# Two x tiles loaded earlier, and four pieces of work moved in the order of issue, in a gated cross-attention layer with a mixture of low-rank experts

### Which function is being tuned?

```python
def layer(x, ctx):
    feat = rmsnorm(ctx, fn_w)                                    # 4 x 64 x 1024
    Q = rmsnorm(layernorm(x) @ Wq + bq, qn_w)
    K = rmsnorm(feat @ Wk + bk, kn_w)
    x = x + tanh(g_x) * (softmax(Q @ K.T / 32) @ feat)
    z = layernorm(x)
    base = z @ W_base.T + b_base
    w = relu(softmax(z @ W_gate.T) - sigmoid(z @ W_thr + b_thr) / 8)
    w = w / where(sum(w) == 0, 1, sum(w))                        # 8 experts of rank 16
    moe = 2 * einsum("nr,ne,eor->no", z @ A, w, B)
    return x + tanh(g_f) * (base + moe)
```

### What was edited?

Tiles 6 and 7 of x get semaphores of their own and are loaded by a new stage, `load_x67`, in the list behind the third `t_load` of the first phase; the loads tied to the statistics of tiles 4 and 5 are left out. `shares` and `fn_low` of the batch before stand ahead of `z` and `zh` of the next batch at j = 2, no longer behind them. `bias` of tile 1 stands behind `y` of the last batch and column block 7, no longer ahead of it. The second half of the split of B22 stands behind its first half, one product of the first pair earlier. For the pairs 2 to 4 of the last phase, `stat` of the next pair's second tile stands behind product 2, no longer behind product 1.

```diff
+        ld_xe = [sem(f"ld_xe{i}") for i in range(NXA)]
...
-                 ("t_load", "T2"), ("wq", 5), ("split", "K5", 0), ("g", 0, 4), ("wq", 6), ("g", 0, 5), ("k", 5),
+                 ("t_load", "T2"), ("load_x67",), ("wq", 5), ("split", "K5", 0), ("g", 0, 4), ("wq", 6), ("g", 0, 5), ("k", 5),
...
-                              7: [("zt", 0, "a21"), ("bias", 1)]}.get(j, [])
+                              7: [("zt", 0, "a21")]}.get(j, [])
                 first.append(("y", b, j))
+                if (b, j) == (B - 1, 7):
+                    first.append(("bias", 1))
...
+                if b > 0 and j == 2:
+                    first += [("shares", b - 1), ("fn_low", b - 1)]
...
-                    first += {0: [("tops", b - 1)], 1: [("norms", b - 1), ("fn_split", b - 1), ("weights", b - 1)], 2: [("shares", b - 1), ("fn_low", b - 1)],
+                    first += {0: [("tops", b - 1)], 1: [("norms", b - 1), ("fn_split", b - 1), ("weights", b - 1)],
...
-                             1: [("attend", t1)] * attends + [("xn", t0), ("stat", t1)],
+                             1: [("attend", t1)] * attends + [("xn", t0)] + [("stat", t1)] * (attends or p == PLAIN),
+                             2: [("stat", t1)] * (not attends and p > PLAIN),
...
-                extra = {0: [("weights", 3), ("chosen", 0), ("stat", 3), ("hd", 0, 1), ("gates", 1), ("shares", 3), ("split", "B22", 0), ("fn_norm", 3),
-                             ("chosen", 1)],
-                         1: [("mt", 0), ("split", "B22", 1)],
+                extra = {0: [("weights", 3), ("chosen", 0), ("stat", 3), ("hd", 0, 1), ("gates", 1), ("shares", 3), ("split", "B22", 0), ("split", "B22", 1),
+                             ("fn_norm", 3), ("chosen", 1)],
+                         1: [("mt", 0)],
...
-                if stage == "x_stat" and i[0] + NXA < NT:
+                if stage == "load_x67":
+                    for t in range(EARLY, LATE):
+                        sp.dma_start(x_slot(t)[:, :], x[t * P:(t + 1) * P, :]).then_inc(ld_xe[t % NXA], 16)
+                elif stage == "x_stat" and i[0] + NXA < NT and not EARLY <= i[0] + NXA < LATE:
...
-                    dve.wait_ge(ld_x[t % NXA], 16 * (t // NXA + 1))
+                    if EARLY <= t < LATE:
+                        dve.wait_ge(ld_xe[t % NXA], 16)
+                    else:
+                        dve.wait_ge(ld_x[t % NXA], 16 * (t // NXA + (t < LATE)))
```

### Where does the old version spend its time?

How to read it: one execution, slowest core, us unless ns; L and a number is a source line. 1 busy time by engine, 2 the same in 40 slices (tenths; PEclk the granted TensorE clock), 3 DMA queues, 4 the chain that set the end, 5 groups by cost and what they waited for, 6 DMA issues and landing times.

```text
span 473.6 us, 6945 instructions
## 1 busy us (share of the span) xinstructions
PE 468.0 (99%) x2481; PEld 399.3 (84%) x2481; DVE 361.7 (76%) x750; ACT 173.8 (37%) x349; POOL 119.8 (25%) x107
## 2 busy tenths in 40 slices
PE   8999999999999999999999999999999999999997
PEld 7898999998887888888888888878888888888886
DVE  1687996588888978879987888968777678877733
ACT  5847532332224305226334625342241421414300
POOL 0020511002344253345242406031230502205000
PEclk9999999999999999999999999999999999999999
DMA  8993129958576378576379640221405032050202
GB/s 320 412 408 118 76 90 389 405 183 286 197 246 248 133 252 283 193 292 229 141 273 419 277 144 36 81 98 46 133 1 175 4 89 90 2 177 1 89 1 89
DMA packets 22114, 84.40 MB, mean 178 GB/s; under 512 B 2624, under 2 KB 3904, under 8 KB 19264
## 3 DMA queue, kind: packets, MB, share of 16 engines
q1 hardware_dynamic: 21792, 83.81, 48.2%
q10 hardware_dynamic: 288, 0.15, 0.1%
HBM read 61.93 MB, written 22.02 MB: 177 GB/s over the span
## 4 chain that ended last, share of the span: by engine, by line
PE 78%; DVE 8%; DMA 8%; issue 3%; ACT 1%; POOL 1%; SPq 0%; DVEq 0%; ACTq 0%
PE bank L769 10%; PE bank L773 10%; PE bank L771 10%; PE bank L649 6%; PE bank L685 5%; PE bank L687 5%; PE bank L686 5%; PE bank L530 4%; PE bank L742 4%; DMA xst<-x_dram 3%; DMA T_low<-t_low_T 2%; DMA xz<-xt_dram 2%; DMA out_dram<-xs 2%; PE bank L599 2%; DVE wl_B L1438 1%
## 5 line engine op out<-in xcount | busy, mean ns | idle before, releaser
L1554 POOL TENSOR_TENSOR small<-small,tiny 128x1 f32<-128x1 f32 (+2 forms) x25 | 23.6, 942 | 167.1 <-DVE small L1183 137.9
L1534 DVE SCALAR_TENSOR_TENSOR xs<-bank,tiny,xs 128x512 f32<-128x512 f32 (+1 forms) x61 | 43.3, 739 | 20.6 <-PE bank L773 14.9
L685 PE MATMUL bank<-xth,gram 128*128 128x512 f32 x144 | 57.3, 398 | 0.0
L687 PE MATMUL bank<-xtl,gram 128*128 128x512 f32 x144 | 56.3, 391 | 0.0
L686 PE MATMUL bank<-xth,gram 128*128 128x512 f32 x144 | 56.1, 390 | 0.0
L769 PE MATMUL bank<-wh_B,zh 128*128 128x512 f32 x116 | 47.0, 405 | 0.1
L769 PE MATMUL bank<-wh_T,zh 128*128 128x512 f32 (+1 forms) x116 | 46.6, 402 | 0.0
L1582 POOL TENSOR_TENSOR sq_sum<-sq_sum,sq 128x512 f32<-128x512 f32 x24 | 32.0, 1333 | 56.5 <-DVE sq L1362 56.5
L773 PE MATMUL bank<-wh_B,zl 128*128 128x512 f32 x116 | 45.6, 393 | 0.0
L771 PE MATMUL bank<-wl_B,zh 128*128 128x512 f32 x116 | 45.4, 391 | 0.0
L773 PE MATMUL bank<-wh_T,zl 128*128 128x512 f32 (+1 forms) x116 | 44.7, 386 | 0.0
(11 more groups left out here) (200 smaller groups left out, 1133.2 us busy)
## 6 DMA issues: line engine op xcount, KB each, us to landing
xst<-x_dram SPq DMA_DIRECT2D x16, 512.0 KB, 4.4
xz<-xt_dram SPq DMA_DIRECT2D x16, 512.0 KB, 7.6
out_dram<-xs SPq DMA_DIRECT2D x14, 512.0 KB, 2.7
xa<-x_dram SPq DMA_DIRECT2D x12, 512.0 KB, 3.4
x<-xa SPq DMA_DIRECT2D x12, 512.0 KB, 3.0
xs<-x SPq DMA_DIRECT2D x12, 512.0 KB, 4.0
wq_raw<-wq_dram SPq DMA_DIRECT2D x8, 512.0 KB, 13.8
t_raw_T<-wb_dram SPq DMA_DIRECT2D x4, 1024.0 KB, 16.7
```

Of the source, the lines that this page charges most:

```text
L685: pe.matmul(acc[:, :], gram[:, g, 0, :], xth[b % 2][:, r, :], start=r == ROWS[j][0], stop=False)
L687: done = pe.matmul(acc[:, :], gram[:, g, 0, :], xtl[b % 2][:, r, :], start=False, stop=r == ROWS[j][-1])
L1534: dve.scalar_tensor_tensor(out=xs[slot][:, cols], in0=bank[n_bank][:, 0:hi - lo], scalar=tg[:, 1:2], in1=xs[slot][:, cols], op0=ALU.mult, ...
```

### How fast was the old version?

| | |
|---|---|
| time, median of 3 (lowest to highest) | 473.64 us (473.56 to 474.06) |
| span of the profiled execution | 473.6 us |
| PE (TensorE) busy | 468.0 us, 99% |
| DVE (VectorE) busy | 361.7 us, 76% |
| ACT (ScalarE) busy | 173.8 us, 37% |
| POOL (GpSimd) busy | 119.8 us, 25% |
| granted TensorE clock | 9 (tenths, 90% or more) in all 40 slices |
| 16 DMA engines | 84.40 MB, mean 178 GB/s |

### What happened to the run time?

About level: a run takes 0.3% less time than it did.

The kernel after takes 472.67 us (median of 15 runs, 472.15 to 473.25) beside 473.92 us before (15 runs, 473.31 to 475.82): a ratio of 0.997, 95% interval 0.996 to 0.998, so 1.25 us less. The forecast was 472.1 us.

The account below looks back on a forecast made before the run. TensorE was taken to bound the kernel, so only its pauses could be won: 1.3 us listed plus 4 x 0.16 hidden gives 1.9 us, of which 1.5 was taken, for 472.1 us, range 471.3 to 473.2.

Parts of the forecast that it names:

- only its pauses can be won: Whole kernel: TensorE is busy 468.0 of 473.6 us and no matrix product goes away, so the gain must come from its pauses.
- the shares, set first, use VectorE's idle time: Ahead of the transposes of px: shares fill VectorE's 0.60 us wait for the next batch's transposed x; 0.6 us won.
- a bias addition of 2.46 us on GpSimd delays the last sum of squares: TensorE's pause behind sq_sum, the last sum of squares: moving the bias addition behind that sum wins 0.3 us.
- the hidden part: In each of four pauses, some 0.16 us drawn as busy because products are drawn longer than their spacing; added as 4 x 0.16.
- the pauses in the product of Wq with the keys and behind mtl: TensorE's pauses from VectorE standing for x tile 7 and from statistics waiting for a tile's load; 0.2 us each.
- the early load uses idle transfer time to spare VectorE: Loading x early falls in a stretch with idle DMA engines and removes VectorE's wait for x tile 7; 0.2 us.
- the split of B22 is worth nothing: The split of B22 moved ahead stands before no listed wait of TensorE, so it was counted as nothing.
- VectorE would hand a little back: VectorE, nearly full around 200 to 240 us, may cause a new wait, so 1.5 of 1.9 us was taken.
- The sum: Listed idle 0.6 + 0.3 + 0.2 + 0.2 = 1.3 us, plus 4 x 0.16 hidden, gives 1.9 us; 1.5 us forecast.

### Why was the prediction right, and where it was off?

**The main cause.** Two of the moves make most of the measured gain. Normalizing the attention shares ahead of the next batch's work on VectorE, and adding the bias of tile 1 behind the last sum of squares on GpSimd, with everything else as before, took 472.90 us where before took 473.76: ratio 0.9973 (0.9958 to 0.9988), beside 0.997 for the whole change; the medians fell by 0.86 and 1.25 us. The other three moves without these two (the early load of x tiles 6 and 7, the split of B22, the later statistics) took 473.48 us, ratio 0.9990 (0.9975 to 1.0004), which cannot be told from no change. How the gain divides between the two is read from traces and not from times: with the shares moved alone the kernel took 473.16 us, ratio 0.9982 (0.9962 to 1.0001), and the bias was not moved alone.

**That TensorE bounds the kernel and only its pauses can be won: right.** TensorE is busy for 99% of the span before and after, with the same 2481 products in the same order, and what the traces of before and after differ by lies in the distances between them.

**That the shares, set first, use VectorE's idle time: right in mechanism, wrong as a fixed size.** VectorE works its list in order, and before the change that list had work waiting for a transfer ahead of work whose data were there. The pause this made ahead of the transposes of px, the normalized shares, was counted as 0.6 us, 0.79 with what the drawing hides. In five traces of kernels with the shares in the old place it was 0.79, 0.19, 1.58, 0.06 and 0.06 us, mean 0.54; in three with them moved it was 0. It depends on when the transposed x of a later batch lands: VectorE stood 0.60 us for it where the pause was 0.79, and 1.37 us where it was 1.58; in the other three, where VectorE did not stand there, it was 0.06 to 0.19. That the move takes out a chance event fits the times: the three kernels with the shares moved never took more than 473.51 us in 39 runs, the three changed kernels with the shares in the old place up to 474.68 in 36. The unchanged kernel ran up to 477.66, but its three runs above 476.5 us had a mean granted clock of 0.996, beside 0.999 to 1.000 in every other run with a clock on record. None of the three was traced, so it is not shown that this pause made them long. The Trainium skill, "TensorE: Matmul & The Clock Gate", section "Architectural detail: the array is 16× 32×32, not 1× 128×128", states that ACT and DVE are strict FIFO. The traces agree: px at 148.60 us stood behind xz, which had waited to 146.80, and at 145.55 us ahead of it.

**That a bias addition of 2.46 us on GpSimd delays the last sum of squares: right, and the one fixed term.** It was counted as 0.3 us, or 0.46 with the hidden part. The pause was 0.41 to 0.45 us in all five traces with the bias ahead and 0 in all three with it behind.

**That the pauses in the product of Wq with the keys and behind mtl, the low half of what the expert product reads, would be won in each execution: this step failed.** The early load and the later statistics were to remove them. The forecast took 0.2 us for each, 0.36 with the hidden part, from a trace of one execution. A second trace of the unchanged kernel had neither. In the five traces with x tile 7 loaded late the first was 0.68, 0.30 and three times 0; in the five with the statistics in the old place the second was 0.41, 0.42 and three times 0. The first was 0 in all three traces with the early load and the second in all three with the statistics moved, but with so many zeros in the old order that does not show that the two moves removed them. The profiled execution that the forecast rested on was a slow one of its kernel: its span of 473.6 us fell to 471.5 in the second trace.

**That the early load uses idle transfer time to spare VectorE: only half.** The two loads are issued at 25.7 and 26.1 us, when the transfer engines were full (share 1.03 from 20 to 30 us), and landed at 42.5 and 43.8 us; the share rose from 0.84 to 1.01 between 30 and 40 us and from 0.29 to 0.40 between 40 and 50, so they did fill idle time, though not at once. VectorE's wait for x tiles fell from 6.5 to 1.1 us, but its wait for the transposed x, a little further on, rose from 0.6 to 4.0 us. It was 4.0 to 5.3 us in all three traces with the early load and at most 0.6 in the five without. The load alone took 473.54 us, ratio 0.9992 (0.9972 to 1.0012).

**That the split of B22 is worth nothing: wrong for that one trace, right for the others.** A pause of 0.34 us stood in front of B22's product in the first trace of before; the view of waits did not list it, since products are drawn past the start of the next (a product that starts at 256.16 us is drawn for 0.39 us, and the next starts at 256.39). In four further traces with the old order of that split it was 0.

**That VectorE would hand a little back: not seen.** The trace of after has no pause at any of the places named here.

**The sum.** 1.9 us was read from one trace and 1.5 us was forecast; 1.25 was measured, within the range. With the means over five traces in the old order, and if the moves take out all of them, 0.54 + 0.43 + 0.20 (keys) + 0.17 (mtl) + 0.07 (B22) = 1.4 us, an estimate from few executions. About half of the 0.57 us between 472.1 and 472.67 is the level: the forecast subtracted from 473.64 us, the median of three runs, while before took 473.92 in 15. The rest, 0.25 us, is the smaller gain. The forecast had taken 0.4 us off its sum for new waits behind VectorE, which did not show; what makes the gain smaller in the traces is that two of the pauses mostly do not come. That the two amounts are alike is luck.

### What carries over to other kernels?

In a queue that works in order, put work whose data are there ahead of work that waits for a transfer: here this took out a pause of 0.06 to 1.58 us, and no run of the kernels with that move took above 473.51 us. Before adding up the pauses of one trace, look at a second trace of the same kernel: here the one that a misplaced addition made came back in every trace with 0.41 to 0.45 us, and the one that hung on a transfer's arrival did not keep its size. Where products overlap in the drawing, read a pause from start to start.

### What did the runs show of the hardware that was not expected?

The start differs between executions by about 1 us. In windows of the first microseconds (busy us and instructions in brackets for PE, weight loads, DVE, ACT, POOL; then granted clock, share of DMA, GB/s), before and then after:

```profile
4.00:8.00 4.00, 4.00 (x13) 3.27 (x12) 1.06 (x3) 1.52 (x3) 0.00 (x0) 1.00 1.03 378
```

```profile
4.00:8.00 4.00, 3.92 (x18) 3.15 (x17) 1.06 (x3) 1.53 (x3) 0.00 (x0) 1.00 1.05 395
```

The same products first start 0.43 us apart and later 0.21 to 0.22; the step from the one to the other came later in before, 13 products in 4 us beside 18, and put after 1.02 us ahead (the fifteenth product starts at 7.16 us in before and at 6.14 in after). The granted clock stands at 1.00 in both windows, so these rows do not show why. The Trainium skill, "TensorE: Matmul & The Clock Gate", section "What's actually happening", states that the number of slow products at a kernel's start varies from run to run; whether that is it here, no row shows. Of this lead only 0.44 us were left at 41 us, where TensorE caught up with the high halves of Wq from ScalarE. All three kernels traced with the early load had a quicker start, 0.74 to 1.01 us ahead of before at the 33rd product. So had the kernel with the shares and the bias alone, by 0.75 us and without the early load, so a quicker start does not need it, and the load alone was not faster.
